# Graph attention on eight cores: first quad in two halves, last two graphs transposed on TensorE

## The edit

- The transposed input of a quad is loaded and split in two halves of 256 tokens rather than in three chunks of 128 features. The q and k projections of the first quad are done in two groups, one for each half (256 columns); the other quads stay whole (512 columns).
- The warm-up is 12 matmuls of 512 columns in place of 40 of 128 columns.
- Graphs 14 and 15 are transposed on TensorE with an identity, 128x128 at a time, into PSUM, and copied to `pT` by ScalarE, in place of VectorE's block transposes and 16 DMAs. The second half of graph 15 is scaled on VectorE rather than GpSimd.
- The row factor was one operation of VectorE on (sum > 0) and the reciprocal. Now GpSimd writes the test into a pair next to the reciprocal, and VectorE reduces the pair by a product; the reciprocal stands as a step of its own in VectorE's order.
- The statistics are split into two steps, and the orders of all engines and the choice of PSUM banks are new.

```diff
 SCALE = float(HIDDEN) ** -0.5
 EPS = 1e-5
-WARM_UP = 40
+WARM_UP = 12
 BIG = 3.0e38
 TURN_BANKS = 4
+HALVES = 2
+HALF_TOK = TOK // HALVES
 NEG_BUFS = 2
 PROB_BUFS = 2
 RING = 4
 MOVES = 16 * BLOCKS * BLOCKS
+LAST_TURNED = 14
 
 
...
         x_sb = [sb(f"x_sb{p}", [P, HIDDEN]) for p in range(RING)]
         adj_sb = [sb(f"adj_sb{p}", [P, QUAD, N]) for p in range(2)]
-        xT_raw = sb("xT_raw", [P, CHUNKS, TOK])
-        xT_hi = [sb(f"xT_hi{p}", [P, CHUNKS, TOK], f32r) for p in range(2)]
-        xT_lo = [sb(f"xT_lo{p}", [P, CHUNKS, TOK], f32r) for p in range(2)]
+        xT_raw = sb("xT_raw", [P, HALVES, CHUNKS, HALF_TOK])
+        xT_hi = [sb(f"xT_hi{p}", [P, HALVES, CHUNKS, HALF_TOK], f32r) for p in range(2)]
+        xT_lo = [sb(f"xT_lo{p}", [P, HALVES, CHUNKS, HALF_TOK], f32r) for p in range(2)]
...
@@ -149,10 +161,20 @@
         shift_done = sem("shift_done")
         out_done = sem("out_done")
 
-        def lo_ready(q, c):
-
-
-            return (first_lo_done, c + 1) if q == 0 else (xT_lo_done, CHUNKS * (q - 1) + c + 1)
+        def lo_ready(q, h):
+
+
+            return (first_lo_done, h + 1) if q == 0 else (xT_lo_done, HALVES * (q - 1) + h + 1)
+
+        def tokens(group):
+
+
+            if group < HALVES:
+                return 0, group, slice(HALF_TOK * group, HALF_TOK * (group + 1))
+            return group - 1, slice(0, HALVES), slice(0, TOK)
+
+        def group_of(t):
+            return t // 2 if t < QUAD else t // QUAD + 1
 
         block = ctx.enter_context(nc.Block())
 
...
+            def load_xT(q, h):
                 if q > 0:
-                    sp.wait_ge(*lo_ready(q - 1, c))
-                sp.dma_start(xT_raw[:, c, :], xT[q, :, c, :]).then_inc(xT_loaded[c], 16)
+                    sp.wait_ge(*lo_ready(q - 1, h))
+                sp.dma_start(xT_raw[:, h, :, :], xT[q, h, :, :, :]).then_inc(xT_loaded[h], 16)
 
             def load_x(t):
...
-            load_weights(0)
-            for k in range(0, 3):
-                load_xT(0, k)
+            load_weights(0); load_xT(0, 0)
             for k in range(1, 6):
                 load_weights(k)
-            load_biases(); load_adj(0); load_weights(6)
-            for k in range(0, 3):
-                load_xT(1, k)
-            load_weights(7)
+            load_adj(0); load_xT(0, 1); load_biases(); load_weights(6); load_xT(1, 0); load_xT(1, 1)
+            load_weights(7); load_adj(1)
             for k in range(0, 4):
                 load_x(k)
...
-            def project_qk(q, n):
-                pe.wait_ge(*emptied[QK_BANK[q][n]])
-                emptied[QK_BANK[q][n]] = (qk_done, QK * q + n + 1)
-                bank = turn_bank[QK_BANK[q][n]]
+            def project_qk(group, n):
+                q, halves, cols = tokens(group)
+                pe.wait_ge(*emptied[QK_BANK[group][n]])
+                emptied[QK_BANK[group][n]] = (qk_done, QK * group + n + 1)
+                bank = turn_bank[QK_BANK[group][n]][:, 0:cols.stop - cols.start]
+                last_half = group if group < HALVES else HALVES - 1
                 pe.wait_ge(w_hi_done, n + 1)
-                for c in range(CHUNKS):
-                    pe.wait_ge(xT_hi_done, CHUNKS * q + c + 1)
-                    nc.tensor.matmul(bank[:, :], w_hi[:, part_cols(n, c)], xT_hi[q % 2][:, c, :], start=(c == 0),
+                pe.wait_ge(xT_hi_done, HALVES * q + last_half + 1)
+                for c in range(CHUNKS):
+                    nc.tensor.matmul(bank, w_hi[:, part_cols(n, c)], xT_hi[q % 2][:, halves, c, :], start=(c == 0),
                                      stop=False)
                 pe.wait_ge(w_lo_done, n + 1)
                 for c in range(CHUNKS):
-                    nc.tensor.matmul(bank[:, :], w_lo[:, part_cols(n, c)], xT_hi[q % 2][:, c, :], start=False,
+                    nc.tensor.matmul(bank, w_lo[:, part_cols(n, c)], xT_hi[q % 2][:, halves, c, :], start=False,
                                      stop=False)
-                for c in range(CHUNKS):
-                    pe.wait_ge(*lo_ready(q, c))
-                    last = nc.tensor.matmul(bank[:, :], w_hi[:, part_cols(n, c)], xT_lo[q % 2][:, c, :],
+                pe.wait_ge(*lo_ready(q, last_half))
+                for c in range(CHUNKS):
+                    last = nc.tensor.matmul(bank, w_hi[:, part_cols(n, c)], xT_lo[q % 2][:, halves, c, :],
                                             start=False, stop=(c == CHUNKS - 1))
                 last.then_inc(qk_psum, 1)
 
...
+            def transpose_probs(t, r):
+                pe.wait_ge(*emptied[PT_BANK[t - LAST_TURNED][r]])
+                emptied[PT_BANK[t - LAST_TURNED][r]] = (pT_done, ROWS * (t - LAST_TURNED) + r + 1)
+                bank = turn_bank[PT_BANK[t - LAST_TURNED][r]]
+                pe.wait_ge(ident_steps, 2)
+                if (t, r // 2) == (BATCH - 1, 1):
+                    pe.wait_ge(last_probs_done, 1)
+                else:
+                    pe.wait_ge(probs_done, 2 * t + r // 2 + 1)
+                for c in range(CHUNKS):
+                    last = nc.tensor.transpose(bank[:, c * N:(c + 1) * N], probs[t % PROB_BUFS][:, CHUNKS * r + c, :],
+                                               ident[:, :])
+                last.then_inc(pT_psum, 1)
+
...
-                pe.wait_ge(moved[pair % 2], MOVES * (pair // 2 + 1))
+                if t < LAST_TURNED:
+                    pe.wait_ge(moved[pair % 2], MOVES * (pair // 2 + 1))
+                else:
+                    pe.wait_ge(pT_done, ROWS * (t - LAST_TURNED + 1))
...
             for _ in range(WARM_UP):
-                nc.tensor.matmul(turn_bank[0][:, 0:P], ones[:, :], ones[:, :], start=True, stop=True)
+                nc.tensor.matmul(turn_bank[0][:, :], ones[:, 0:P], ones[:, :], start=True, stop=True)
             for k in range(0, 6):
...
+            for k in range(0, 6):
+                project_qk(1, k)
+            scores(0); project_v(0); project_v(1); scores(1); project_qk(2, 0); project_qk(2, 1)
...
+            project_qk(4, 2); project_qk(4, 3); scores(11); project_qk(4, 4); project_qk(4, 5)
+            attend(6); attend(7); scores(12); project_v(10); project_out(6); project_v(11)
+            project_out(7); scores(13); project_v(12); attend(8); attend(9); project_v(13)
+            project_out(8); project_out(9); scores(14); project_v(14); project_v(15); attend(10)
+            attend(11); scores(15); project_out(10); project_out(11)
+            for k in range(0, 4):
+                transpose_probs(14, k)
+            transpose_probs(15, 0); transpose_probs(15, 1); attend(12); attend(13)
+            transpose_probs(15, 2); project_out(12); transpose_probs(15, 3); project_out(13); attend(14)
+            attend(15); project_out(14); project_out(15)
 
...
-                if t >= PROB_BUFS:
+                if PROB_BUFS <= t < LAST_TURNED + PROB_BUFS:
                     act.wait_ge(turned_done, 2 * (t - PROB_BUFS) + r // 2 + 1)
+                elif t >= PROB_BUFS:
+                    act.wait_ge(pT_psum, ROWS * (t - PROB_BUFS - LAST_TURNED) + r + 1)
...
+            def keep_pT(t, r):
+                pair, g = t // 2, t % 2
+                act.wait_ge(pT_psum, ROWS * (t - LAST_TURNED) + r + 1)
+                if pair >= 2:
+                    act.wait_ge(oT_psum, 2 * (pair - 1))
+                out = pT[pair % 2][:, :, g, CHUNKS * r:CHUNKS * (r + 1), :].rearrange("p b u n -> p u b n")
+                nc.scalar.activation(out, turn_bank[PT_BANK[t - LAST_TURNED][r]][:, 0:HIDDEN]
+                                     .rearrange("p (u b n) -> p u b n", u=CHUNKS, b=BLOCKS), ACT.Copy)\
+                    .then_inc(pT_done, 1)
...
+            keep_w_hi(0); keep_xT_hi(0, 0); keep_w_hi(1); keep_w_hi(2); keep_qk(0, 0); keep_w_hi(3)
+            keep_qk(0, 1); keep_w_hi(4); keep_w_hi(5)
+            for k in range(2, 5):
+                keep_qk(0, k)
+            keep_xT_hi(0, 1); keep_bias_hi(); keep_qk(0, 5); keep_qk(1, 0); keep_w_hi(6); keep_qk(1, 1)
...
+            keep_oT_hi(10); keep_oT_hi(11); exp_row(15, 0); exp_row(15, 1); keep_v(14); keep_v(15)
+            exp_row(15, 2); exp_row(15, 3); keep_pT(14, 0); normalise(10)
+            for k in range(1, 4):
+                keep_pT(14, k)
+            keep_pT(15, 0); normalise(11); keep_pT(15, 1); keep_oT_hi(12); keep_oT_hi(13)
+            keep_pT(15, 2); keep_pT(15, 3); normalise(12); keep_oT_hi(14); keep_oT_hi(15)
+            for k in range(13, 16):
...
+            def invert_sum(t, h):
+                dve.wait_ge(exp_done, ROWS * t + 2 * (h + 1))
+                nc.vector.reciprocal(factors[t % 2][:, half(h), 0], row_sum[t % PROB_BUFS][:, half(h)])\
+                    .then_inc(inv_done, 1)
+
             def row_factor(t, h):
-                dve.wait_ge(exp_done, ROWS * t + 2 * (h + 1))
-                nc.vector.reciprocal(inv_sum[t % 2][:, half(h)], row_sum[t % PROB_BUFS][:, half(h)])\
-                    .then_inc(inv_done, 1)
```

(85 more changed lines are left out.)

263 lines of the change are left out of this document (123 added, 140 removed).

## What the kernel has to compute

```python
def reference(x, adj, Wq, Wk, Wv, bv, Wo, bo):
    # x (128, 128, 384), adj (128, 128, 128); 12 heads of 32, float32
    q = (x @ Wq.T).reshape(B, N, 12, 32)
    k = (x @ Wk.T).reshape(B, N, 12, 32)
    v = (x @ Wv.T + bv).reshape(B, N, 12, 32)
    a = einsum('bnhd,bmhd->bhnm', q, k) * 384 ** -0.5 + adj[:, None, :, :]
    pad_mask = all(a == 0, axis=-1)
    a = softmax(where(pad_mask[..., None], -inf, a), axis=-1)
    o = einsum('bhnm,bmhd->bnhd', nan_to_num(a), v).reshape(B, N, 384)
    y = x + o @ Wo.T + bo
    return (y - mean(y)) / sqrt(var(y) + 1e-5)
```

## Where the time went without the edit

| | before |
|---|---|
| time, median of 3 runs | 179.63 us (179.51 to 180.31) |
| time of the profiled execution | 180.32 us |
| its span, slowest core (core 3) | 178.0 us |
| spans of the 8 cores | 175.5 to 178.0 us |
| mean granted TensorE clock of core 3 | 0.955 |
| busy share PE / DVE / ACT / POOL | 86% / 76% / 71% / 58% |
| share of the chain that ended last: PE / DVE / SyncE's queue | 53% / 18% / 13% |

### One profiled run, no edit

One profiled execution on the slowest core, in us unless ns is written; L12 is line 12 of the kernel. 1 busy time (PEld: TensorE's weight loads), 2 busy tenths in 40 slices (PEclk: granted clock), 3 DMA queues, 4 the chain that ended last, 5 costly groups with the idle time before them and its releaser, 6 DMA issues.

```text
span 178.0 us, 4512 instructions; the slowest of 8 cores (175.5 to 178.0 us)
## 1 busy us (share of the span) xinstructions
PE 153.6 (86%) x1344; PEld 131.0 (74%) x1344; DVE 135.7 (76%) x604; ACT 125.9 (71%) x478; POOL 103.8 (58%) x112
## 2 busy tenths in 40 slices
PE   7999999999996799999899999999996542992870
PEld 7988888787994687789697879798894431871760
DVE  0346048999989979979999999989999998373160
ACT  4258649999988969998799979739899581223202
POOL 2000807777779979957896967818767864132011
PEclk9999999999999799999999999999999996599697
DMA  5899940001665666364845664666663166766702
GB/s 124 208 300 315 295 117 0 4 4 32 158 160 127 158 155 195 84 155 114 235 124 127 147 168 121 160 140 194 161 186 111 43 156 158 197 169 160 229 0 88
DMA packets 14235, 25.72 MB, mean 144 GB/s; under 512 B 2946, under 2 KB 7810, under 8 KB 14212
## 3 DMA queue, kind: packets, MB, share of 16 engines
q1 hardware_dynamic: 14212, 25.45, 53.5%
HBM read 9.71 MB, written 3.15 MB: 72 GB/s over the span
## 4 chain that ended last, share of the span: by engine, by line
PE 53%; DVE 18%; SPq 13%; issue 7%; POOL 4%; DMA 2%; DVEq 1%; ACT 0%; POOLq 0%
SPq L191 12%; PE turn_bank L234 8%; PE turn_bank L238 7%; PE turn_bank L242 7%; DVE neg_a L463 7%; PE score_bank L273 5%; PE turn_bank L312 5%; PE turn_bank L288 3%; PE turn_bank L306 3%; POOL probs L606 2%; DMA pT<-staging 2%; DVE staging L493 2%; PE turn_bank L258 2%; PE turn_bank L261 2%; PE turn_bank L257 2%
## 5 line engine op out<-in xcount | busy, mean ns | idle before, releaser
L371 ACT ACTIVATE probs<-neg_a,fold 128x128 f32<-128x128 f32 x192 | 74.3, 392 | 5.5 <-DVE fold L463 5.4
L606 POOL TENSOR_TENSOR probs<-probs,row_scale 128x768 f32<-128x768 f32 x32 | 47.1, 1471 | 10.9 <-DVE row_scale L482 9.6
L463 DVE CUSTOM_DVE_ANT_0 neg_a<-score_bank,adj_sb 128x128 f32<-128x128 f32 x192 | 42.9, 283 | 2.8 <-PE score_bank L273 2.8
L600 POOL TENSOR_TENSOR fold<-neg_a 128x384 f32<-128x384 f32 x32 | 32.4, 1014 | 16.7 <-DVE fold L463 16.7
L371 ACT ACTIVATION_READ_ACCUMULATOR probs<-neg_a,fold 128x1 f32 x192 | 36.6, 191 | 0.0
L493 DVE STREAM_TRANSPOSE staging<-probs 128x768 f32<-128x768 f32 x32 | 30.6, 966 | 0.0
L615 POOL TENSOR_TENSOR inv_std<-var_eps,minus_half 128x1 f32<-128x1 f32 x16 | 8.8, 549 | 23.8 <-DVE var_eps L520 23.8
L288 PE MATMUL turn_bank<-pT,v_sb 128*32 128x128 f32 x384 | 15.5, 303 | 8.1 <-DMA pT<-staging 7.1
L234 PE MATMUL turn_bank<-xT_hi,w_hi 128*128 128x512 f32 x72 | 22.2, 418 | 0.0
L594 POOL TENSOR_TENSOR xT_lo<-xT_raw,xT_hi 128x512 fp32r<-128x512 f32 x9 | 11.5, 1289 | 17.6 <-ACT xT_hi L339 17.4
L238 PE MATMUL turn_bank<-xT_hi,w_lo 128*128 128x512 f32 x72 | 21.1, 403 | 0.0
(11 more groups left out here) (42 smaller groups left out, 274.9 us busy)
## 6 DMA issues: line engine op xcount, KB each, us to landing
pT<-staging SPq DMA_DIRECT2D x128, 96.0 KB, 2.2
xT_raw<-xT_dram SPq DMA_DIRECT2D x12, 256.0 KB, 3.6
x_sb<-x_dram SPq DMA_DIRECT2D x16, 192.0 KB, 4.2
out_dram<-y_sb SPq DMA_DIRECT2D x16, 192.0 KB, 2.8
staging<-wqk_dram SPq DMA_DIRECT2D x6, 192.0 KB, 7.2
adj_sb<-adj_dram SPq DMA_DIRECT2D x4, 256.0 KB, 5.5
staging<-wv_dram SPq DMA_DIRECT2D x1, 576.0 KB, 8.7
staging<-wo_dram SPq DMA_DIRECT2D x1, 576.0 KB, 8.6
```

Of the source, the lines that this page charges most:

```text
L371: last = nc.scalar.activation(probs[t % PROB_BUFS][:, u, :], neg_a[t % NEG_BUFS][:, u, :], ACT.Exp, bias=fold[t % NEG_BUFS][:, u, N // 2:N ...
L463: last = nc.vector.tensor_tensor_reduce(out=neg_a[t % NEG_BUFS][:, u, :], in0=score_bank[:, r, c * N:(c + 1) * N], in1=adj_sb[q % 2][:, b, ...
L600: nc.gpsimd.tensor_tensor(fold[t % NEG_BUFS][:, u, 0:N // 2], neg_a[t % NEG_BUFS][:, u, 0:N // 2], neg_a[t % NEG_BUFS][:, u, N // 2:N], AL ...
L606: nc.gpsimd.tensor_tensor(probs[t % PROB_BUFS][:, u, :], probs[t % PROB_BUFS][:, u, :], row_scale[t % 2][:, u].unsqueeze(2).broadcast_to([ ...
```

## Timing with the edit

Faster: a run takes 7.2% less time than it did.

| | before | after |
|---|---|---|
| time, median | 179.9 us (179.51 to 180.31) | 167.23 us (165.86 to 167.68) |
| ratio to before | 1 | 0.928 (95% interval 0.9225 to 0.933) |
| span of the slowest core | 178.0 us | 163.6 us |
| spans of the 8 cores | 175.5 to 178.0 us | 160.2 to 163.6 us |
| busy share PE / DVE / ACT / POOL | 86 / 76 / 71 / 58% | 90 / 77 / 78 / 67% |

By the ratio the change takes 7.2% off, about 13 us.

What follows compares the result with a forecast made beforehand. Bounds: warm-up and first quad's arrival, then a full TensorE, then SyncE's issue of the last pair's DMAs. Span 178.0 - 4 (start) - 7.5 (end) = 166.5 us; time predicted 168 us, range 162 to 174.

Steps and rivals of the forecast that it cites:

- What bounds the start and the end: Start: TensorE's warm-up of 8.79 us and the whole first quad's arrival; end: 11.46 us issuing the last pair's 16 DMAs.
- The start's gain of 4 us: Start: projecting half the first quad earlier ends TensorE's work before the middle some 4 us earlier, carried through the middle.
- The end gains 7.5 us by the transposes: End: with the last pair transposed on TensorE, last attends start 11.5 us earlier, 7.5 us of it the end's own gain.
- Attend of graph 12 at 147.7 us, last attends at about 154 us, then 12.5 us: End: graphs 12 and 13's DMAs land at 147.7 us, last attends start near 154 us, 12.5 us remain as before.
- The new orders only shift the middle: Middle: TensorE is busy 30.00 of 30 us, so this stage only shifts unless the new orders open gaps; no gain counted.
- The sum of 168 us: Whole kernel: 178.0 - 4 - 7.5 = 166.5 us of span, or 168 to 168.5 us of time.
- The strongest way to be slower: Every graph's chain: row factor over GpSimd holds VectorE about 0.7 us for 16 graphs, giving 182 us; slower 0.04.

## Afterwards

### Why the prediction was right, and where it was not

The main cause of the 13 us: the last pair of graphs no longer goes through block transposes and 16 DMAs, and the new orders let the graphs before it through early enough for that to count. With the block DMAs of the last pair put back, and the last scaling on GpSimd with them, the kernel took 174.61 us (ratio 0.968), 7.2 us more. Transposing that pair on TensorE in the otherwise unchanged old kernel gained only 2.4 us (ratio 0.987). With both the start and the last pair's transposes taken back, the new orders, the loads in halves, the short warm-up and the new row factor kept 3.2 us (ratio 0.982). These two add to 5.6 us; together, in the kernel after with the first quad projected whole, they make 12.7 us (ratio 0.9295). The difference of 7.1 us is far beyond the intervals, which are 1 to 1.5 us to either side for each.

The reason that they are worth more together, as the traces of these runs show it, is that two ways led to the end. One is the last pair: end of softmax, 10 to 11.5 us of DMA issue, landing, attend at 165.51 us. The other is the pair before: DMAs issued from 140.16 us, landing, attend at 151.74 us, then TensorE's projections and attends, with which it was through at 161.22 us (165.51 less 4.29 us of idle time). With the last pair's transposes put among them, that work takes some 10.8 us and ends as late as 164.84 us (the old kernel with the transposes on TensorE: 154.08 to 164.84 us). So taking away the first way alone brings the last attends forward by 0.7 us on the slowest core and 1.9 us on the median of the eight. The new orders without the transposes shorten the second, with DMAs that begin 5.6 us earlier at 134.54 us, but the last pair's DMAs begin only 1.0 us earlier on the slowest core and 2.7 us on the median. Only both shorten both: the last attends then begin at 152.52 us.

- **What bounds the start and the end, by the prediction: warm-up and arrival of the whole quad; SyncE's issue of the last pair's DMAs.** Right. In the kernel after the first projections begin at 6.04 us (predicted: near 5.5), the first scores at 20.79 us (predicted: about 20).
- **The start's gain of 4 us runs through the middle, because TensorE is full there.** This is the step that failed. With the first quad projected whole, the kernel took 0.3 us more (ratio 0.9295 against 0.928, within the noise), though the first scores came 3.3 us later on the slowest core and 1.9 us later on the median of the eight. That run leaves the short warm-up in place, so it tests the halves and not the whole term of 4 us. In two other pairs of kernels the halves were worth more. The delays by the whole first quad, as medians of the eight cores of one profiled execution each, in us:

| whole against halved first quad | first scores | scores of graph 15 | DMAs of graphs 12, 13 begin | last attends | span |
|---|---|---|---|---|---|
| all else as after | 1.9 | 0.9 | 1.3 | 0.9 | 0.9 |
| last pair on block DMAs | 3.5 | 4.0 | 3.4 | 2.8 | 2.6 |
| half of the block DMAs of graphs 12 and 13 left out | 3.4 | 3.2 | 3.0 | 2.7 | 2.8 |

The times rise by 0.3, 2.6 and 1.9 us. So the shift does run through the full middle in the last two pairs; in the first it was smaller from the start on, and half of it was gone by the scores of graph 15. Why is open. What the traces show of a place that can hide a delay is SyncE's list: in the kernel after it is at work without a gap from the DMAs of graphs 10 and 11 at 118.54 us to the end of those of graphs 12 and 13 at 143.49 us. The last block transpose of graphs 12 and 13 ends at 131.05 us (130.07 + 0.98), but SyncE is still busy with stores and loads and issues their DMAs from 132.84 us; projected whole, the transpose ends at 132.94 us and the DMAs start at 134.06 us. So on the slowest cores a delay of 1.9 us has become 1.2 us, and the issue then took 9.96 us in place of 10.65. With half of these DMAs left out the kernel took 164.55 us, and with the first quad whole on top of that 166.47 us. That does not prove that these DMAs hid the start, since the delay in this pair was already 3.0 us when they began, against 1.3 us with all else as after.
- **The end gains 7.5 us by the transposes.** The size holds in the kernel after, where taking them back costs 7.2 us (up to 0.7 us of it by the last scaling on GpSimd). The reasoning put it down to the transposes alone, and it is not theirs alone: in the old orders they are worth 2.4 us, and 0.7 us (ratio 0.996) when they stand in front of graph 12's attend. The sum had counted, without saying so, the new grouping of the attends of graphs 12 and 13 and of their projections.
- **Attend of graph 12 at 147.7 us, last attends at about 154 us, then 12.5 us.** Measured 145.18, 152.52 and 11.1 us. From the first of these to the second it took 7.3 us on this core, 5.7 to 7.4 us over the eight (predicted: 6 to 7). The last stretch is 1.4 us shorter, and 1.3 us of that is in the last 48 products, which took 1.52 us in place of 2.78, at full granted clock with no idle time before them. The new order counts here too: in the old kernel with the transposes on TensorE these products also took 1.52 us, but the stretch stayed at 12.5 us, with 1.32 us of TensorE waiting for a copy that ScalarE had put behind a normalisation.
- **The new orders only shift the middle.** Too low: they and the small parts keep 3.2 us by themselves and are needed for most of the 7.2 us. This term stood at nothing, and it makes up much of what the start did not bring. Taken singly, the start, the transposes and the rest come to 0.3 + 7.2 + 3.2 = 10.7 us; the other 2.3 us of the 13 are there only with start and transposes together. The sum of 168 us came out near 167.23 us because the errors cancel, and that is luck. The sum itself is slightly off: 166.5 us of span and the 2.3 us between span and time make 168.8 us, not 168 to 168.5.
- **The strongest way to be slower: the row factor's hop over GpSimd costs 0.7 us for each graph.** It did not happen. GpSimd's small test takes 0.23 us, and the longest that VectorE idled for it was 1.6 us, ahead of the very last row factor and beside the DMAs of graphs 12 and 13; with the row factor back on VectorE as one operation the kernel took 167.30 us, the same. Nor is the new row factor a gain, though it takes 6.3 us of busy time off VectorE.

Two things stay open. What part of the 3.2 us each of the orders, the loads in halves, the warm-up and the PSUM banks has was not tried, nor was a better place for the transposes in the old orders sought beyond two. And why the start was worth 0.3 us in one pair of kernels and 1.9 to 2.6 us in two others is not shown.

### What to carry to other kernels

Before a gain at the end is counted, follow the second-longest way there as well: taking a wait away is worth only what that second way leaves, and a change of order that looks like a side matter may be what makes room. A shift at the start is not a gain until it is seen at the end: here between 0.3 and 2.6 us of it arrived, and an engine that is 100% busy in between did not settle how much. When two gains are expected to add, take both back in one run too. And before a delay is followed from stage to stage, compare all cores: the slowest core of one profile against the slowest of another put the delay of the first scores at 3.3 us, where the medians of the eight put it at 1.9.

### What the runs showed of the hardware

A small operation of VectorE with two inputs in SBUF can last as long as the operation of GpSimd that runs beside it. In the kernel before, the row factor (128x6 elements, 0.17 us as a rule) lasted 1.20 us and ended at 87.42 us; GpSimd's operation of 1.27 us had begun just before it and ended at 87.39 us. VectorE's and then GpSimd's timeline:

```profile
86.22 1.20 DVE L482 SCALAR_TENSOR_TENSOR row_scale<-abs_sum,inv_sum 128x6 f32<-128x6 f32 x1
```

```profile
86.12 1.27 POOL L594 TENSOR_TENSOR xT_lo<-xT_raw,xT_hi 128x512 fp32r<-128x512 f32 x1 [0.39 <-ACT xT_hi L339]
```

With the row factor put back as one operation on the sum and the reciprocal into the kernel after, the longest was 1.67 us (81.17 to 82.84 us, with GpSimd's operation from 80.98 to 82.82 us). The product of a pair has one input, and its 32 operations took 0.12 to 0.17 us each. This is what the Trainium skill says in "SBUF — State Buffer", section "SBUF: two separate sides": VectorE and GpSimd share a pair of ports, which goes to one of them for a whole instruction, and a VectorE operation with two SBUF inputs needs it. The traces agree, with both ends within 0.03 us of each other.

TensorE's granted clock was 0.50 from 146 to 148 us in the kernel after, behind 1.48 us and 1.71 us of idle time, and 48 products took 2.71 us there; with the block DMAs of that pair halved the first wait was 1.08 us and the second was gone, the clock 1.00, and the same products took 1.52 us. So 1.2 of the 3.6 us which that run gained on core 0 are the clock's.

One DMA of 96 KB costs SyncE's queue 0.59 us as a rule, so that the 16 of a pair take 9.9 to 11.5 us with a landing of 2.2 us behind. This issue is the longest piece of a pair's way to its attend. The DMA engines themselves were busy for a share of 0.60 in the middle of the kernel after.
